# Two graph layers on one core: block offsets read into VectorE's registers eight steps at a time in place of four

## What was changed

The offsets of up to eight steps of a stage are read in one load, into a list of twelve; the last four of that list hold the offsets of the previous stage's last four steps, which are still added at the start of the next stage and are read in a load of four. Which engine does what, the order of the additions and every wait on a semaphore stay. A stage of `TS` steps takes (TS - 4) / 8 loads, rounded up, and one for its last four steps.

```diff
--- before.py
+++ after.py
@@ -944,9 +944,9 @@
                     V.tensor_scalar(oh_m[:, slot, :], iota_p[:, :], local[s % 2][:, t:t + 1], None,
                                     ALU.is_equal).then_inc(s_ohm, 1)
 
-            def offsets(s, t):
+            def offsets(s, t, n):
                 _, got = nc.values_load_multi_w_load_instructions(
-                    tile_off[s % 3][0:1, t:t + LAG], engines=[mybir.EngineType.DVE], min_val=0,
+                    tile_off[s % 3][0:1, t:t + n], engines=[mybir.EngineType.DVE], min_val=0,
                     max_val=(NB - 1) * D, skip_runtime_bounds_check_because="step_tiles() clamps them")
                 return got
 
@@ -957,10 +957,14 @@
 
             def steps_of_phase(m, side=None, summed=None, after=None):
 
+                got = [None] * (2 * LAG)
                 for t in range(TS[m]):
                     back = (m, t - LAG) if t >= LAG else (m - 1, TS[m - 1] - LAG + t) if m not in (0, CH) else None
-                    if back and t % LAG == 0:
-                        got = offsets(*back)
+                    if back and t < LAG and t == 0:
+                        got[LAG:] = offsets(back[0], back[1], LAG)
+                    if back and back[0] == m and back[1] % (2 * LAG) == 0:
+                        n = min(2 * LAG, TS[m] - LAG - back[1])
+                        got[:n] = offsets(m, back[1], n)
                     if back and t % 2 == 0:
                         dve.wait_ge(s_msg, MS[back[0]] + back[1] + 2)
                     if m + 1 < NS:
@@ -975,14 +979,14 @@
                     elif m + 1 < NS:
                         one_hot(m + 1, t + AH - TS[m])
                     if back:
-                        accumulate(back[0], got[t % LAG], back[1])
+                        accumulate(back[0], got[back[1] % (2 * LAG) if back[0] == m else LAG + t], back[1])
                         if summed and back[0] == m:
                             summed(back[1] + 1)
                     if after:
                         after(t)
 
             def last_sums(m, summed=None):
-                got = offsets(m, TS[m] - LAG)
+                got = offsets(m, TS[m] - LAG, LAG)
                 for u in range(LAG):
                     t = TS[m] - LAG + u
                     if u % 2 == 0:
```

## What the kernel has to compute

```python
h = relu(layernorm(x))                                     # x is 3125 x 256
support = h @ L0_weight
x = x + segment_sum(support[src] * edge_weight[:, None], dst, 3125) + L0_bias   # 50000 edges
h = relu(layernorm(x))
xt = einsum('ni,rio->rno', h, L1_weight)                   # 8 relations, 256 x 256 each
out = segment_sum(xt[edge_type, dst], src, 3125)           # sums by src, gathers by dst
x = x + relu(out + L1_bias)
```

## The kernel as it stood

| | |
|---|---|
| time, median of 3 runs | 1233.84 us (1233.79 to 1234.56) |
| the profiled execution: its own time, its span | 1232.63 us, 1230.8 us |
| busy: TensorE, VectorE, ScalarE, GpSimd | 1002.4, 1009.4, 742.8, 855.8 us |
| VectorE busy from 175 to 450 us | 271.23 of 275 us |
| VectorE busy from 480 to 765 us | 215.18 of 285 us |
| chain of waits, 175 to 450 us | L956 24.1%, L941 21.4%, issue 11.0%, L889 10.3%, the offset loads 2.6% |
| chain of waits, 450 to 765 us | table matmuls L1398 41.1%, messages L1283 23.5% |
| chain of waits, 930 to 1070 us | gathers L487 34.1%, L1283 22.3%, gather transfers 20.9%, issue 15.2% |
| offset loads from 175 to 450 us | 59 of 226 |

### Its profile

The page is one execution under the profiler, slowest core; times in us unless marked ns, Lnnn a source line. Parts: engine busy times, 40 slices in busy tenths (PEclk is TensorE's granted clock), DMA queues, the critical chain, the costliest instruction groups (busy, mean ns, idle before and its releaser), DMA issues.

```text
span 1230.8 us, 22570 instructions
## 1 busy us (share of the span) xinstructions
PE 1002.4 (81%) x5501; PEld 745.6 (61%) x5501; DVE 1009.4 (82%) x3611; ACT 742.8 (60%) x1932; POOL 855.8 (70%) x868
## 2 busy tenths in 40 slices
PE   4689968988998779999999967777777677786776
PEld 3577947776777557777788745555455453343433
DVE  7999979999999997779777649899888776555554
ACT  6897739998899496555554369775788860000000
POOL 1687757777777677777777037777777777777774
PEclk7799969999899899999999979989999998868786
DMA  4411123333333436666666333333333333444443
GB/s 151 106 32 37 39 83 103 102 101 104 101 102 104 151 95 185 205 203 195 196 209 202 107 125 107 105 105 105 105 105 104 105 104 109 121 119 119 123 123 93
DMA packets 84148, 147.38 MB, mean 120 GB/s; under 512 B 17399, under 2 KB 58890, under 8 KB 84026
## 3 DMA queue, kind: packets, MB, share of 16 engines
q0 software_dynamic: 39936, 103.19, 30.5%
q1 hardware_dynamic: 44090, 42.75, 10.4%
HBM read 112.81 MB, written 32.99 MB: 118 GB/s over the span
## 4 chain that ended last, share of the span: by engine, by line
DVE 34%; PE 29%; POOL 11%; issue 10%; DMA 8%; ACT 5%; DVEq 1%; POOLq 0%; SPq 0%; ACTq 0%
PE bank L1283 14%; POOL rows L487 11%; PE bank L1398 11%; DVE x_sb L956 9%; DMA rows<-table,idx 7%; DVE oh_m L941 5%; DVE oh_t L889 5%; PE bank L1264 3%; DVE oh_p L877 3%; ACT oh_f L540 3%; DVE oh_f L882 2%; DVE oh_m L944 2%; DVEq L948 1%; DMA x_sb<-in_x_dram 1%; ACT x_sb L510 1%
## 5 line engine op out<-in xcount | busy, mean ns | idle before, releaser
L487 POOL DMA_INDIRECT rows<-table,idx x784 | 761.5, 971 | 305.9 <-issue 262.2
L1283 PE MATMUL bank<-rows,oh_m 128*128 x1808 | 620.5, 439 | 157.6 <-DMA rows<-table,idx 54.4
L1283 PEld LDWEIGHTS bank<-rows,oh_m 128*128 128x128 f32 x1808 | 316.9, 207 | 287.0 <-issue 261.9
L956 DVE TENSOR_TENSOR x_sb<-x_sb,bank 128x256 f32 x904 | 371.5, 411 | 7.3 <-PE bank L1283 5.7
L1264 PE MATMUL bank<-oh_t,oh_f 125*128 125x220 bf16 (+3 forms) x2450 | 318.0, 252 | 10.6 <-DVE oh_t L889 9.4
L540 ACT ACTIVATE oh_f<-oh_p,ew_part 125x128 bf16<-125x128 f16 x775 | 296.9, 687 | 47.8 <-DVE oh_p L877 47.6
L1264 PEld LDWEIGHTS bank<-oh_t,oh_f 125*128 125x128 f16 (+1 forms) x2450 | 258.7, 119 | 88.6 <-ACT oh_f L540 10.5
L540 ACT ACTIVATE oh_f<-oh_p,hi 125x128 f16<-125x128 f16 x400 | 269.9, 675 | 61.3 <-DVE oh_p L877 61.0
L540 ACT ACTIVATE oh_f<-oh_p,lo 125x128 f16<-125x128 f16 x400 | 271.1, 678 | 0.0
L889 DVE TENSOR_SCALAR oh_t<-iota_t,pos_t 125x220 bf16<-125x220 f16 (+3 forms) x730 | 203.4, 299 | 29.0 <-PE bank L1283 27.9
L944 DVE TENSOR_SCALAR oh_m<-iota_p,local 128x128 f32<-128x128 f32 x464 | 143.5, 309 | 74.6 <-PE bank L1283 73.4
(11 more groups left out here) (171 smaller groups left out, 645.3 us busy)
## 6 DMA issues: line engine op xcount, KB each, us to landing
table<-stage SPq DMA_DIRECT2D x100, 256.0 KB, 2.8
rows<-table,idx POOLq DMA_INDIRECT x784, 2.8
table<-stage SPq DMA_DIRECT2D x25, 128.0 KB, 1.7
x_sb<-in_x_dram SPq DMA_DIRECT2D x4, 768.0 KB, 11.7
x_sb<-in_x_dram SPq DMA_DIRECT2D x1, 3072.0 KB
out_dram<-rows SPq DMA_DIRECT2D x24, 128.0 KB
w_sb<-in_L_gnn_weight_dram SPq DMA_DIRECT2D x2, 1024.0 KB, 7.9
scattered<-pay,place POOLq DMA_INDIRECT x70
```

The costliest lines, as they stand in the source:

```text
L487: pool.indirect_dma_start(out=ring_rows(s)[:, g % RR, :], out_offset=None, in_=table[:, :], in_offset=bass.IndirectOffsetOnAxis(ap=idx[s % ...
L956: V.tensor_tensor(acc[:, ds(off, D)], acc[:, ds(off, D)], message_bank(s, t), ALU.add).then_inc(s_acc, 1)
L1283: TE.matmul(message_bank(m, t), oh_m[:, (MS[m] + t) % OR, :], rows_flat[m][:, ds(slot, D)], start=True, stop=True).then_inc(s_msg, 1)
```

## Expected

VectorE was taken as the limit from 175 to 450 us, then mostly TensorE, then GpSimd's gathers. 1.2 us in the first stretch and nothing later made about 1 us of 1233.84: 1232.8 us, range 1228.5 to 1236.0.

## Measured

The kernel needs nearly the same time, 0.23% more.

The changed kernel takes 1237.03 us (median of 20 runs, 1234.99 to 1239.15) against 1234.01 us for the kernel before, run beside it (20 runs, 1231.9 to 1236.24): a ratio of 1.0023, 95% interval 1.0016 to 1.0029. It is slower by 3.0 us by the medians and by 2.8 us by the ratio. The profiled execution's span is 1235.6 us, 4.8 us longer than before; the executions of one kernel lie up to 2.2 us from their median, so only what adds up step by step is read from the pair of traces.

A forecast was written before the change was run, and what follows sets the result against it.

The forecast's parts named there:

- The step that failed: Register loads: 319 ns for one value and 343 for four, 8 ns a value, so an estimated 375 ns for eight.
- That the loads of four are hidden: First stretch, 175 to 450 us: a load listed with 0.34 us costs 0.04 us, so 29 removed gain 1.2 us.
- the rival by which the loads lie bare: First stretch: the chain's listing is right, 9 us gained, 1225 us; faster by over 0.2% had chance 0.24.
- The slower rival: First stretch: two loads back to back, 0.69 us, outlast the queue; 10 us lost, 1243.5 us; slower had chance 0.14.
- That the later stages give nothing: From 450 us TensorE hides the gain; from about 725 us gathers on GpSimd set the pace: gain 0.

## Looking back

### Why the prediction was wrong: the load of eight was taken for 375 ns and lasts 598

**The main cause.** A gain of about 1 us was forecast, 1232.8 us. The kernel became 3.0 us slower (median 1237.03 us against 1234.01, ratio 1.0023) because a register load of eight values lasts 598 ns where one of four lasts 343. In stage 0, the first of the five edge stages, VectorE is the limit, and there 598 ns outlast the work that is queued in front of the load. The median step with such a load grew from 0.777 to 0.900 us; 10 of 26 steps grew by less than 0.05 us, most of them behind a longer step that hid the load. The 26 steps make 2.31 of the 2.45 us that the stage lost. With loads of eight in stage 0 alone the ratio was 1.0026 (1.0014 to 1.0039); with them everywhere but in stage 0 it was 1.0001 (0.9992 to 1.0010).

**The step that failed** is the length of the new load. From 319 ns for one value and 343 for four the prediction drew 8 ns a value and 375 ns for eight, and then put the longer loads at no cost. The measured length is 598 ns, and it costs a plain step 0.12 us. With the room that the trace shows, about 0.49 us (worked out below), a load of 375 ns would have cost nothing. The two points do not lie on a line that goes on. The durations fit loads that fetch four values at a time when they begin at a multiple of four, one fetch for one value and one for four, so that the two points only compared a fetch of one with a fetch of four; that is inferred from the durations alone. Eight, twelve and sixteen values measured 594 to 598, 848 and 1106 ns, about 255 for each further four.

The Trainium skill, "Runtime: NRT & Kernel Launch", section "Instruction fetch mechanics", gives about 200 ns a register for loads by way of "uncached AXI", and speaks of those around a launch. The offsets here lie in SBUF; loads that begin off a multiple of four come near that figure all the same, with about 220 ns for each further value, and those that begin on one do not. The Trainium skill, "DMA: Bandwidth & Descriptors", section "Latency and other measured facts", gives `tensor_load` a floor of about 600 ns and does not say from which memory. No run here agrees, since loads of one value took 304 to 325 ns.

**That the loads of four are hidden** was right, and more so than forecast. Each removed load was put at 0.04 us and 29 of them at 1.2 us gained; the steps of stage 0 that lost their load took 0.775 us before and 0.776 after, so the gain was nothing. This also settles the rival by which the loads lie bare for the 0.34 us that the chain of waits lists, 9 us in all: the chain names the load because the next instruction was handed over behind it, not because VectorE stood still.

**Why 343 ns are hidden and 598 are not.** In VectorE's program the load stands behind the addition of the step before, and that addition is handed over to the engine only after the addition ahead of it has ended. So little is queued when the load starts. In the changed kernel's trace the load starts 0.21 us before that addition does, and the engine's next place comes 0.33 us after the addition's start. The instruction behind the load starts 0.05 us after the load's end. So a load stays hidden up to about 0.21 + 0.33 - 0.05 = 0.49 us. 343 ns fit, and 598 miss by 0.11 where 0.10 to 0.13 us were bare in plain steps. With two loads of four back to back, 0.71 us together, 0.22 us should be bare, and 0.23 were measured (that kernel took 1238.44 us, ratio 1.0044). A load behind a step with the three wide 0.55 us instructions (L877, L881, L882) has more queued ahead of it, and there nothing is bare.

**The slower rival** was told as two loads back to back with 0.35 us bare on each of 28 loads, 10 us. Its mechanism is what happened: a longer load outlasts the queue. Its sizes were too large, because the room is about 0.49 us and not the 0.34 that its sum implies, and because some loads stay hidden. Even the kernel with two such loads, built, lost 4.7 us in stage 0, and the changed one 2.45, with 16 of 26 steps longer by more than 0.06 us.

**That the later stages give nothing** held: with loads of eight in these alone the kernel took 1233.88 us against 1233.41. The prediction's reasons were that TensorE sets the pace while it makes the second layer's table, and the gathers after that. In the profiled pair the steps of stage 1 with a load of eight grew by a mean of 0.14 us, 3.7 us in all, but the stage by only 0.7, so other waits took up most of it. GpSimd's pauses between gathers from 760 to 900 us are 28.9 us in all before and after. The later stages pass a delay of stage 0 on: the first gather of the second table left 3.4 us later in the profiled pair.

**What placing the load elsewhere showed.** Put between the step's one-hot for the messages and its addition in stage 0 alone, a load of the same length (596 ns) is hidden in plain steps (0.775 us), and the ratio fell to 1.0012 (1.0002 to 1.0022). About half of the loss stayed by the ratio, 0.8 us of it at two loads that follow instructions which wait for one another. With this place in all stages the kernel is 5.0 us slower than before (ratio 1.0043, 1.0030 to 1.0057): there the load also stands behind the wait for a message, and VectorE sat idle for 21.7 us before additions, where the kernel before has 0.6. That TensorE then waits for these additions is argued, not shown by itself. So the length alone does not cost the time; the length against what is queued does. How the rest of the loss in that kernel divides was not followed further.

### What to carry to other kernels

Fewer instructions are no gain where each was hidden and the merged one is longer than its cover: compare the new duration with the time from the load's start to the engine's next free place. Do not extend a cost per element from two points that may lie within one transfer; take the duration of the very size, or price the other slope as a case of its own. Let a load of register values begin at a multiple of four, and place it where long, independent instructions are queued and no wait on another engine stands just ahead.

### What the runs showed of the hardware that was not expected

A register load's time goes by where it begins: five values from a multiple of four took 595 ns, five from elsewhere 1184 ns, nearly twice as long, and seven from elsewhere 1623 ns, longer than sixteen from a multiple of four (1106 ns). Where the next multiple of four is one value away does not help: five from there took 1184 ns as well.
